# A perceiver block on eight cores: TensorE takes the products of two attention steps at a time

## The chip, the cores and the metric

The kernel runs on the 8 cores of one Trainium2 chip (two dies of four cores, 0 to 3 and 4 to 7). Each core computes the same program on its own share: cores 0 to 3 work on the first sequence of the batch, cores 4 to 7 on the second, and nothing is exchanged between them. The metric is device microseconds (us) of the slowest core in one execution. A core has five engines that run side by side and meet at semaphores: TensorE (PE, matrix products into the eight banks of PSUM), VectorE (DVE), ScalarE (ACT), GpSimd (POOL) and SyncE (SP, which starts most transfers).

## What is computed

The reference is six sublayers in a row on a latent of 2 x 256 x 256, with a context of 2 x 4096 x 128. The part that the change touches is the first, a cross-attention of 16 heads of 16 dimensions from 256 latents to 4096 context rows:

```python
Q = (x @ Wq.T).reshape(B, xN, NUM_HEADS, HEAD_DIM)
KV = (z @ Wkv.T).reshape(B, zN, 2, NUM_HEADS, HEAD_DIM)
attn = jnp.einsum('bqhd,bkhd->bhqk', Q, K) * SCALE
attn = jax.nn.softmax(attn, axis=-1)
O = jnp.einsum('bhqk,bkhd->bqhd', attn, V).reshape(B, xN, DIM)
return O @ Wo.T
```

Behind it come a state-space layer, a Fourier mixing layer, a second cross-attention with one head, a self-attention with a sparse choice of queries, and a mixture of eight experts. They are the same before and after the change.

## The kernel before

The kernel is written engine by engine: each engine has its own list of instructions in the order in which it takes them, and semaphores join the lists. No scheduler moves anything.

The 16 heads are taken as 8 pairs (`NP`), one **pass** of `heads_pass(p)` for each (about 20 us), and a pass has 16 **steps** (`STEPS`), each over 256 of the 4096 keys. In a step a head pair has two tiles of 128 keys by 512 (two key tiles of 256 latents), one for each head `j`. The work of a step is spread over the engines like this:

- **Scores** (`scores`, `score_half`): TensorE makes the logits of a step, two products for each head from 49 rows (keys and queries split in high and low parts, and the row maximum as an extra row), the first head in array rows from 0, the second from 64. Each tile goes to one of three PSUM banks in turn (`SCORE_BANKS = (4, 5, 6)`).
- **Exponentials**: ScalarE takes each tile from its bank and writes `exp` of it into `probs`, a ring of 8 tiles (line 647). It signals `p_ready`.
- **Values** (`values`): TensorE multiplies the exponentials of a step by the values of both heads (four products of 17 columns, all into bank 7, `PV_BANK`), adding up over the pass. It signals `pv_done`.
- **Maxima** (`max_half`): the softmax of the next pass needs the row maxima ahead of time, so during pass p TensorE also makes the logits of pair p+1 the other way round (one unit of 128 latents by 512 keys for both heads in each step) into two pairs of banks, and VectorE reduces each unit to its row maxima (`mxp`, line 1319).

With a unit of maxima at hand, `scores` sets its products in between, head by head. Each head first waits in `score_free` until ScalarE has emptied the bank that its tile gets, which is that of the tile three before it:

```python
for j in range(2):
    score_free(pe, p, st, j)
    score_half(p, st, j, 0)
    max_half(*unit, 1 - j, last=j == 1)
    score_half(p, st, j, 1).then_inc(s("s_ready"), 1)
```

Scores run two steps ahead of the values: at step st TensorE takes the scores of st + 2 and then the values of st. The tiles are numbered in the order of `SCORE_ORDER`. At step 13 (`TURN_STEP`) the maxima of the next pass are turned into a row (`max_turn`, four products of one column into the next score bank, which counts as a tile in `SCORE_ORDER`), and ScalarE copies that row into the queries (`max_row`) before the exponentials of step 15. After the first exponential of step 1 of a pass, ScalarE also copies the finished sums of the pass before out of bank 7 (`o_raw`, line 651), which waits for its last `values`. In pass 1, after the values of steps 1, 5, 9 and 13 (`KEY_STEPS`), TensorE projects a part of the keys of the later passes (`project_late_k`), ScalarE and VectorE split it, and SP stores it. In the last pass there are no more maxima, and `scores` waits for both banks before it starts.

Of the kernel before, what the change touches and what calls it, by code (L numbers as in the profile page):

```python
# [34 lines left out]
NP = H // 2  # L35
KT = S // P
STEPS = KT // 2
# [12 lines left out]
LEAD, TURN_STEP, MORE_UNITS = 5, STEPS - 3, (2, 6)  # L50
KEY_STEPS = (1, 5, 9, 13)
GATHER_STEP, OUT_STEP = 5, 11
# [17 lines left out]
def perceiver(nc, a):  # L70
    ctx = ExitStack()
    with ctx:
# [183 lines left out]
        def s(name):  # L256
            if name not in sems:
                sems[name] = ctx.enter_context(nc.semaphore(name))
            return sems[name]
# [15 lines left out]
        def keys_at(p, st):  # L275

            return [KEY_STEPS.index(st)] if p == 1 and st in KEY_STEPS else []

        def units_at(p, st):

            n = UNITS * p + st + LEAD
            if p == 0:
                n = 3 + st + sum(m < st for m in MORE_UNITS)
            at = range(n, n + 1 + (p == 0 and st in MORE_UNITS))
            return [(1 + n // UNITS, n % UNITS) for n in at if n < UNITS * (NP - 1)]
# [19 lines left out]
        def score_free(engine, *entry):  # L305

            at = SCORE_ORDER.index(entry) - 3
            if at >= 0:
                held = SCORE_ORDER[at]
                if len(held) == 1:  # L310
                    engine.wait_ge(s("nm_row"), 2 * (held[0] + 1))
                else:
                    engine.wait_ge(s("p_ready"), tile_of(*held) + 1)
# [442 lines left out]
        def _(pe):  # L756
# [47 lines left out]
            def max_half(p, un, j, last):  # L804

                c, qt = units_of(un)
                r = HP * j
                if not last:
                    if p == 0 and un == 0:
                        pe.wait_ge(s("q0_in"), 16 * 6)  # L810
                        pe.wait_ge(s("ones_row"), 2)
                        pe.wait_ge(s("nm_zero"), 2)
                    if p == 1 and un == 0:
                        pe.wait_ge(s("q_in"), 16 * 8)
                        pe.wait_ge(s("ones_row"), 4)
                    if un % (2 * QT) == 0:
                        pe.wait_ge(s(f"ks_in{p % 2}{c // 2}"), stack_counts(p))
                    max_free(pe, p, un)
                ins = mm(ps[:, max_bank(p, un) + j, :], q_stack[r:r + RS, p, qt * P:(qt + 1) * P],
                         k_stack[r:r + RS, p % 2, c * PK:(c + 1) * PK])  # L820
                if last:
                    ins.then_inc(s("mx_ready"), 1)

            def max_unit(p, un):
                for j in (1, 0):
                    max_half(p, un, j, last=j == 0)

            def max_turn(p):

                pe.wait_ge(s("nm_ready"), p + 1)
                score_free(pe, p)
                for c in range(2 * QT):
                    ins = mm(ps[0:1, score_bank(p), c * P:(c + 1) * P], nm_t[:, c:c + 1], ident_r)
                ins.then_inc(s("nmt_ready"), 1)
# [24 lines left out]
            def values(p, st):  # L860
                if st == 0 and p >= 1:

                    pe.wait_ge(s("o_evac"), p)
                pe.wait_ge(s("p_ready"), tile_of(p, st, 1) + 1)
                for bk in range(2):
                    for j in range(2):
                        r, kt = RP * (2 * j + bk), 2 * st + bk
                        ins = mm(ps[r:r + VW, PV_BANK, 0:L], v_all[:, kt, 2 * p + j, :],
                                 probs[:, tile_of(p, st, j) % PRING, bk * L:(bk + 1) * L], st == 0, st == STEPS - 1)
                ins.then_inc(s("pv_done"), 1)  # L870
# [22 lines left out]
            def next_scores(p, st, unit=None):  # L893

                if st < STEPS or p + 1 < NP:
                    scores(p + st // STEPS, st % STEPS, unit)
                elif unit is not None:
                    max_unit(*unit)

            def heads_pass(p):  # L900
                for st in range(STEPS):
                    if p + 1 < NP and st == TURN_STEP:
                        max_turn(p + 1)
                    units = units_at(p, st)
                    next_scores(p, st + 2, units[0] if units else None)
                    values(p, st)
                    for unit in units[1:]:
                        max_unit(*unit)
                    for c in keys_at(p, st):
                        project_late_k(c)  # L910
                    if p == NP - 1 and st == GATHER_STEP:
                        gather_heads(0)
                    if p == NP - 1 and st == OUT_STEP:
                        out_product(0)

            pe.wait_ge(s("wkv_in"), 16)
# [222 lines left out]
            for k in range(8 * QT):  # L1139

                unit, hq, qt = k // 2, k // (2 * QT), (k // 2) % QT
                c, q = hq // 2, slice(qt * P, (qt + 1) * P)
# [503 lines left out]
```

## Time and profile before

| what | before |
|---|---|
| median of 3 runs | 421.18 us (420.89 to 422.71) |
| profiled execution | 421.08 us, of which the slowest core's span (core 6) is 419.4 us |
| spans of the other cores | 408.8 to 418.3 us |
| PE busy | 384.1 us (92%) |
| DVE busy | 289.3 us (69%) |
| ACT busy | 211.5 us (50%) |
| POOL busy | 74.7 us (18%) |
| line 1319, maxima on DVE | 128 instructions, 1223 ns each on the mean |
| line 647, exponentials on ACT | 256 instructions, 599 ns each on the mean |

The span runs from a core's first to its last instruction; 1.7 us of the profiled execution lie around it. PE stands for matrix products, PEld for the loading of weights into TensorE, which can run beside a product. A busy engine in such a table is an average over stages with different limits, and an instruction counts as busy while it drains. The heads fill the stretch from about 49 to 225 us of the span, some 42% of it.

### The profile page before, as it was taken

To read this page: it belongs to the slowest core of one execution; us is meant where nothing else is said; L and a number is where in the kernel's file an instruction comes from. 1 tells how busy PE (TensorE), PEld (TensorE's weight loads), DVE (VectorE), ACT (ScalarE), POOL (GpSimd) and SP (SyncE) were. 2 spreads that over 40 slices of the span, in tenths; PEclk is the share of its full clock that TensorE was granted. 3 is DMA by queue.
4 is the path that set the end of the run, shared out by engine and by line. 5 is a ranking of instruction groups with operands and counts; after the bars stand their busy time and mean duration, and the time that the engine had idled before them with its cause. 6 is when DMAs were issued, how large, how long until landed. Compare 5 with 4: busy or idle time off the path is not lost.

```text
span 419.4 us, 7544 instructions; the slowest of 8 cores (408.8 to 419.4 us)
## 1 busy us (share of the span) xinstructions
PE 384.1 (92%) x2916; PEld 236.6 (56%) x2916; DVE 289.3 (69%) x403; ACT 211.5 (50%) x410; POOL 74.7 (18%) x97
## 2 busy tenths in 40 slices
PE   1899898888899999999988898998998999999996
PEld 0455544434355555555533475447888997974553
DVE  6369797747579999999922168996597765923231
ACT  1433676646479899899898733210304315322200
POOL 8850000000097000000000005772000004300000
PEclk9989998969779999999999999999999889999999
DMA  7477696336512398983000099400910000091000
GB/s 197 125 162 133 104 201 126 90 123 205 172 46 86 91 273 226 244 223 101 2 2 0 13 320 326 197 2 6 349 47 2 0 2 0 7 345 52 0 2 6
DMA packets 16420, 48.28 MB, mean 115 GB/s; under 512 B 3568, under 2 KB 8192, under 8 KB 15232
## 3 DMA queue, kind: packets, MB, share of 16 engines
q1 hardware_dynamic: 14224, 45.80, 38.7%
q10 hardware_dynamic: 2160, 2.00, 1.9%
q8 instruction: 23, 0.38, 0.4%
q14 instruction: 13, 0.11, 0.1%
HBM read 37.33 MB, written 7.14 MB: 106 GB/s over the span
## 4 chain that ended last, share of the span: by engine, by line
PE 64%; issue 10%; SPq 10%; DVE 7%; ACT 4%; DMA 3%; POOL 1%; ACTq 1%; POOLq 0%; DVEq 0%
PE ps L758 62%; SPq L361 6%; ACT probs L647 3%; DVE h_st L1401 3%; DVE ps L1395 2%; SPq L352 2%; DMA ct_raw<-in_ctxT 2%; PE ps L1234 1%; DMA k_stack<-k_parts 1%; ACTq L614 1%; SPq L416 1%; POOL rstd L469 1%; PE ps L774 0%; DVE stats L1288 0%; SPq L369 0%
## 5 line engine op out<-in xcount | busy, mean ns | idle before, releaser
L1319 DVE TENSOR_REDUCE mxp<-ps 128x2 f32<-128x1024 f32 x128 | 153.6, 1223 | 16.4 <-PE ps L758 15.5
L647 ACT ACTIVATE probs<-ps 128x512 f32<-128x512 f32 x256 | 137.6, 599 | 23.5 <-PE ps L758 14.2
L758 PE MATMUL ps<-q_stack,k_stack 49*128 49x256 f32 x512 | 96.3, 318 | 10.4 <-ACT probs L647 7.5
L758 PEld LDWEIGHTS ps<-q_stack,k_stack 49*128 49x128 f32 x512 | 63.6, 193 | 67.7 <-ACT probs L647 56.2
L758 PE MATMUL ps<-k_stack,q_stack 49*128 49x512 f32 x256 | 93.5, 471 | 2.1 <-DMA k_stack<-k_parts 1.5
L758 PE MATMUL ps<-probs,v_all 128*17 128x256 f32 x1024 | 84.0, 402 | 0.2 <-ACT probs L647 0.2
L758 PEld LDWEIGHTS ps<-k_stack,q_stack 49*128 49x128 f32 x256 | 45.1, 191 | 8.8 <-issue 3.6
L469 POOL TENSOR_TENSOR rstd<-mv,minus_half 128x2 f32<-128x2 f32 x6 | 4.4, 726 | 171.6 <-DVE mv L1291 171.6
L758 PE MATMUL ps<-ct_raw,w_kv 128*128 128x512 f32 x32 | 18.3, 701 | 10.5 <-DMA ct_raw<-in_ctxT 8.5
L758 PEld LDWEIGHTS ps<-probs,v_all 128*17 128x17 f32 x1024 | 17.2, 96 | 18.7 <-issue 1.7
L544 POOL TENSOR_TENSOR hc<-h_st,c_bc 128x256 f32<-128x256 f32 x31 | 21.8, 722 | 17.2 <-DVE h_st L1401 10.4
L530 POOL TENSOR_TENSOR ct_hi<-ct_raw,one_col 128x1024 fp32r<-128x1024 f32 x4 | 7.6, 1892 | 87.8 <-DMA k_parts<-k_lo 87.8
L758 PE MATMUL ps<-hc,ident 128*128 128x256 f32 x64 | 21.3, 426 | 1.9 <-POOL hc L544 1.0
L705 ACT ACTIVATE p<-p 128x512 f32<-128x512 f32 x16 | 10.0, 632 | 25.1 <-DVE p L1460 25.1
L1331 DVE RECIPROCAL xn<-ps 128x128 f32<-128x128 f32 x4 | 3.8, 951 | 24.8 <-PE ps L758 24.8
L1401 DVE TENSOR_TENSOR_SCAN h_st<-a_dec,ps 128x256 f32<-128x256 f32 x32 | 20.2, 674 | 0.5
L758 PE MATMUL ps<-w_kv,ct_raw 128*128 128x256 f32 x64 | 19.0, 428 | 0.4 <-DVE k_lo L1306 0.4
L758 PE MATMUL ps<-p,ctxN 128*128 128x256 f32 x64 | 17.9, 414 | 1.2 <-ACT p L705 1.2
L598 ACT ACTIVATE v_all<-ps 128x512 f32<-128x512 f32 x16 | 9.6, 598 | 15.3 <-PE ps L758 15.1
L758 PEld LDWEIGHTS ps<-ct_raw,w_kv 128*128 128x128 f32 x32 | 6.5, 224 | 18.8 <-issue 16.7
L687 ACT ACTIVATE c_bc<-ps 128x256 f32<-128x256 f32 x16 | 6.0, 383 | 21.8 <-POOL hc L544 19.4
L758 PEld LDWEIGHTS ps<-hc,ident 128*128 128x128 f32 x64 | 9.8, 188 | 10.5 <-POOL hc L544 9.9
(265 smaller groups left out, 545.8 us busy)
## 6 DMA issues: line engine op xcount, KB each, us to landing
w<-in_w SPq DMA_DIRECT2D x8, 2048.0 KB, 15.6
k_stack<-k_parts SPq DMA_DIRECT2D x48, 128.0 KB, 3.1
k_stack<-k_parts SPq DMA_DIRECT2D x48, 64.0 KB, 3.4
ct_raw<-in_ctxT SPq DMA_DIRECT2D x8, 256.0 KB, 8.2
k_stack<-k_hi SPq DMA_DIRECT2D x32, 64.0 KB, 2.3
k_parts<-k_hi SPq DMA_DIRECT2D x4, 512.0 KB, 2.7
k_parts<-k_lo SPq DMA_DIRECT2D x4, 512.0 KB, 3.6
w_all<-in_packed SPq DMA_DIRECT2D x2, 1006.0 KB, 7.8
```

The source lines that it names most:

```text
L352: sp.dma_start(kd[rows_of, hl, c * CK:(c + 1) * CK], f32(part[P // 2 if m == 0 else 0:, c, :])).then_inc(s(f"k_out{c}"), 16)
L361: sp.dma_start(f32(k_stack[r:r + DH, p, c * CK:(c + 1) * CK]), f32(part[dims:dims + DH, c, :])).then_inc(s(f"ks_in{p}{c}"), 16)
L469: pool.tensor_tensor(rstd, mv[:, :, 1:2].rearrange("p h a -> p (h a)"), minus_half, ALU.pow).then_inc(s("ln_rstd"), 1)
L530: pool.tensor_tensor(ct_hi[:, part], ct_raw[:, part], one_col.to_broadcast([P, CK]), ALU.mult).then_inc(s("ct_parts"), 1)
L544: pool.tensor_tensor(hc[:, k % 4, :], h_st[:, k % 4, :], c_bc[:, n % 2, :], ALU.mult).then_inc(s("hc_ready"), 1)
L598: act.activation(v_all[:, 2 * v:2 * v + 2, :, 0:DH], ps[:, value_bank(v), :].rearrange("p (k h d) -> p k h d", k=2, d=DH), ACT.Copy).then_ ...
L647: act.activation(probs[:, g % PRING, :], ps[:, score_bank(p, st, j), :], ACT.Exp, scale=SCALE).then_inc(s("p_ready"), 1)
L705: act.activation(p4[:, k % 4, :], p4[:, k % 4, :], ACT.Exp).then_inc(s("p4_ready"), 1)
L758: return pe.matmul(out, lhsT, rhs, start=start, stop=stop, skip_group_check=True)
L1319: dve.tensor_reduce(mxp[:, p % 2, :, qt, c:c + 1], ps[:, bank:bank + 2, :], AX.X, ALU.max).then_inc(s("mx_used"), 1)
L1395: dve.tensor_tensor(b_in, u, ps[:, n % 2, 0:L].unsqueeze(1).to_broadcast([P, KF, L]), ALU.mult).then_inc(s("b_used"), 1)
L1401: dve.tensor_tensor_scan(h_st[:, k % 4, :], a_dec[:, c, n:n + 1].to_broadcast([P, L]), b_in[:, c, :], 0.0, ALU.mult, ALU.add).then_inc(s(" ...
```

## The change

The loop over steps in `heads_pass` goes in twos. TensorE takes the scores of two steps (with the turn of the maxima and the units of maxima that belong to them), and after them the values of two steps; the later parts (`project_late_k`, `gather_heads`, `out_product`) follow the second. What each product computes, which bank it uses, what it waits for and what it signals stay the same, and so do the lists of all other engines.

```diff
             def heads_pass(p):
-                for st in range(STEPS):
-                    if p + 1 < NP and st == TURN_STEP:
-                        max_turn(p + 1)
-                    units = units_at(p, st)
-                    next_scores(p, st + 2, units[0] if units else None)
-                    values(p, st)
-                    for unit in units[1:]:
-                        max_unit(*unit)
-                    for c in keys_at(p, st):
+                for st in range(0, STEPS, 2):
+
+                    for ahead in range(2):
+                        if p + 1 < NP and st + ahead == TURN_STEP:
+                            max_turn(p + 1)
+                        units = units_at(p, st + ahead)
+                        next_scores(p, st + ahead + 2, units[0] if units else None)
+                        for unit in units[1:]:
+                            max_unit(*unit)
+                    for ahead in range(2):
+                        values(p, st + ahead)
+                    for c in [c for ahead in range(2) for c in keys_at(p, st + ahead)]:
                         project_late_k(c)
-                    if p == NP - 1 and st == GATHER_STEP:
+                    if p == NP - 1 and st == GATHER_STEP - 1:
                         gather_heads(0)
-                    if p == NP - 1 and st == OUT_STEP:
+                    if p == NP - 1 and st == OUT_STEP - 1:
                         out_product(0)
```

TensorE's list in the middle of a pass, before the change: the values of one step, the scores of a step (`ps<-q_stack,k_stack`) with its unit of maxima (`ps<-k_stack,q_stack`), and the values of the next.

```order
L758 MATMUL ps<-probs,v_all 17x256 [waits p_ready]
L758 MATMUL ps<-probs,v_all 17x256 x3
L758 MATMUL ps<-q_stack,k_stack 128x256 [waits p_ready]
L758 MATMUL ps<-k_stack,q_stack 128x512 [waits mx_used,ks_in12]
L758 MATMUL ps<-q_stack,k_stack 128x256
L758 MATMUL ps<-q_stack,k_stack 128x256 [waits p_ready]
L758 MATMUL ps<-k_stack,q_stack 128x512
L758 MATMUL ps<-q_stack,k_stack 128x256
L758 MATMUL ps<-probs,v_all 17x256 [waits p_ready]
L758 MATMUL ps<-probs,v_all 17x256 x3
```

The same place of TensorE's list after the change:

```order
L758 MATMUL ps<-q_stack,k_stack 128x256
L758 MATMUL ps<-q_stack,k_stack 128x256 [waits p_ready]
L758 MATMUL ps<-k_stack,q_stack 128x512
L758 MATMUL ps<-q_stack,k_stack 128x256
L758 MATMUL ps<-q_stack,k_stack 128x256 [waits p_ready]
L758 MATMUL ps<-k_stack,q_stack 128x512 [waits mx_used,ks_in12]
L758 MATMUL ps<-q_stack,k_stack 128x256
L758 MATMUL ps<-q_stack,k_stack 128x256 [waits p_ready]
L758 MATMUL ps<-k_stack,q_stack 128x512
L758 MATMUL ps<-q_stack,k_stack 128x256
L758 MATMUL ps<-probs,v_all 17x256 [waits p_ready]
L758 MATMUL ps<-probs,v_all 17x256 x3
```

The values that stood between two steps of scores have moved behind the second one, where they are followed by the values of the next step.

At the turn of the maxima (`ps<-ident_r,nm`) in a pass, TensorE's list before the change:

```order
L758 MATMUL ps<-probs,v_all 17x256 [waits p_ready]
L758 MATMUL ps<-probs,v_all 17x256 x3
L758 MATMUL ps<-ident_r,nm 1x128 [waits p_ready,nm_ready]
L758 MATMUL ps<-ident_r,nm 1x128 x3
L758 MATMUL ps<-q_stack,k_stack 128x256 [waits p_ready]
L758 MATMUL ps<-k_stack,q_stack 128x512 [waits mx_used]
L758 MATMUL ps<-q_stack,k_stack 128x256
L758 MATMUL ps<-q_stack,k_stack 128x256 [waits p_ready]
L758 MATMUL ps<-k_stack,q_stack 128x512
L758 MATMUL ps<-q_stack,k_stack 128x256
L758 MATMUL ps<-probs,v_all 17x256 [waits p_ready]
L758 MATMUL ps<-probs,v_all 17x256 x3
```

And after the change, from the end of the scores of step 14 on:

```order
L758 MATMUL ps<-q_stack,k_stack 128x256
L758 MATMUL ps<-ident_r,nm 1x128 [waits p_ready,nm_ready]
L758 MATMUL ps<-ident_r,nm 1x128 x3
L758 MATMUL ps<-q_stack,k_stack 128x256 [waits p_ready]
L758 MATMUL ps<-k_stack,q_stack 128x512 [waits mx_used]
L758 MATMUL ps<-q_stack,k_stack 128x256
L758 MATMUL ps<-q_stack,k_stack 128x256 [waits p_ready]
L758 MATMUL ps<-k_stack,q_stack 128x512
L758 MATMUL ps<-q_stack,k_stack 128x256
L758 MATMUL ps<-probs,v_all 17x256 [waits p_ready]
L758 MATMUL ps<-probs,v_all 17x256 x3
```

The values of step 12 no longer stand ahead of the turn, so the turn and the scores of step 15 follow those of step 14 directly. ScalarE's list has the same rows as before.

## Rows read from the trace of the kernel before

**Rows 1.** Spans and mean granted TensorE clock: first and slowest core.

```profile
core 0: 408.8 us, clock 0.983
core 6: 419.4 us, clock 0.958
```

**Rows 2.** Chain that ended last, in order of time: start us, us, what.

```profile
63.73 4.01 DMA k_stack<-k_parts
...
110.58 101.17 PE ps L758 x1042
```

**Rows 3.** TensorE's loads of weights, one step: start us, us, what, [idle before <-releaser].

```profile
126.10 0.18 PEld L758 LDWEIGHTS ps<-q_stack,k_stack 49*128 49x128 f32 x1 [0.42 <-ACT probs L647]
...
126.77 0.13 PEld L758 LDWEIGHTS ps<-probs,v_all 128*17 128x17 f32 x8
127.33 0.18 PEld L758 LDWEIGHTS ps<-q_stack,k_stack 49*128 49x128 f32 x1 [0.42 <-ACT probs L647]
```

**Rows 4.** TensorE's products with values around the same step.

```profile
125.78 0.40 PE L758 MATMUL ps<-probs,v_all 128*17 128x256 f32 x4
...
126.77 0.63 PE L758 MATMUL ps<-probs,v_all 128*17 128x256 f32 x8
```

**Rows 5.** ScalarE's two exponentials of the same step.

```profile
126.65 0.60 ACT L647 ACTIVATE probs<-ps 128x512 f32<-128x512 f32 x1
...
127.14 0.59 ACT L647 ACTIVATE probs<-ps 128x512 f32<-128x512 f32 x1
```

**Rows 6.** VectorE's maxima: from 49 us on, and around the same step.

```profile
49.48 10.27 DVE L1319 TENSOR_REDUCE mxp<-ps 128x2 f32<-128x1024 f32 x9 [0.43 <-PE ps L758]
...
125.65 3.67 DVE L1319 TENSOR_REDUCE mxp<-ps 128x2 f32<-128x1024 f32 x3
```

**Rows 7.** TensorE's loads ahead of pass 0, where steps 0 and 1 follow directly.

```profile
48.71 0.18 PEld L758 LDWEIGHTS ps<-q_stack,k_stack 49*128 49x128 f32 x1 [1.09 <-ACT v_all L598]
...
49.90 0.18 PEld L758 LDWEIGHTS ps<-q_stack,k_stack 49*128 49x128 f32 x1 [0.43 <-ACT probs L647]
```

**Rows 8.** TensorE's loads in pass 6, second head's products and the values behind.

```profile
195.42 0.18 PEld L758 LDWEIGHTS ps<-k_stack,q_stack 49*128 49x128 f32 x1
...
195.85 0.13 PEld L758 LDWEIGHTS ps<-probs,v_all 128*17 128x17 f32 x8
```

**Rows 9.** TensorE's loads at the turn of the maxima, pass 4.

```profile
173.50 0.20 PEld L758 LDWEIGHTS ps<-ident_r,nm 128*1 128x1 f32 x4 [0.42 <-issue]
173.83 0.18 PEld L758 LDWEIGHTS ps<-q_stack,k_stack 49*128 49x128 f32 x1
```

**Rows 10.** Copies of the finished sums, 67 to 217 us: busy us, mean ns | idle before.

```profile
L651 ACT ACTIVATE o_raw<-ps 128x256 f32<-128x256 f32 x6 | 2.3, 384 | 1.9 <-PE ps L758 1.9
```

**Rows 11.** TensorE's loads in the last pass, which has no maxima.

```profile
221.97 0.33 PEld L758 LDWEIGHTS ps<-q_stack,k_stack 49*128 49x128 f32 x4 [0.66 <-ACT probs L647]
...
223.22 0.22 PEld L758 LDWEIGHTS ps<-q_stack,k_stack 49*128 49x128 f32 x2 [0.65 <-ACT probs L647]
```

**Rows 12.** TensorE's loads after a late key projection, pass 1.

```profile
101.53 0.18 PEld L758 LDWEIGHTS ps<-q_stack,k_stack 49*128 49x128 f32 x1 [1.46 <-ACT probs L647]
...
101.96 0.13 PEld L758 LDWEIGHTS ps<-probs,v_all 128*17 128x17 f32 x8
```

**Rows 13.** TensorE's loads of one step at granted clock 0.50.

```profile
112.81 0.28 PEld L758 LDWEIGHTS ps<-q_stack,k_stack 49*128 49x128 f32 x1 [0.83 <-ACT probs L647]
...
114.95 0.28 PEld L758 LDWEIGHTS ps<-q_stack,k_stack 49*128 49x128 f32 x1 [0.83 <-ACT probs L647]
```

**Rows 14.** Busy us by stretch (count), PEclk, DMA: last of three at clock 0.50, sum.

```profile
110.80:121.00 10.20, 10.20 (x70) 5.07 (x68) 5.51 (x6) 6.22 (x13) 4.78 (x3) 0.50 0.38 141
sum 20.40, PE 20.40 PEld 9.60 DVE 11.40 ACT 10.99 POOL 4.78; mean PE 6.80 PEld 3.20 DVE 3.80 ACT 3.66 POOL 1.59
```

**Rows 15.** Busy us by stretch of core 6 in the heads, same columns.

```profile
122.00:202.00 80.00, 80.00 (x912) 43.44 (x907) 77.99 (x68) 72.56 (x141) 11.15 (x6) 1.00 0.61 164
202.00:222.00 20.00, 18.03 (x209) 8.67 (x207) 10.12 (x10) 18.00 (x35) 0.00 (x0) 1.00 0.01 2
```

## The prediction

> **What bounds the kernel now.** I read the spans first: core 6 sets the time with 419.4 us, core 0 needs 408.8, and the slower core has the lower granted clock, 0.958 against 0.983 [rows 1]. Then the chain of waits: of the heads it holds one unbroken stretch of TensorE, 101.17 us from 110.58 on [rows 2]. So every microsecond that TensorE's list gains or loses there moves the end. Behind the heads nothing waits for a fixed moment, so I let a change of the heads pass on in full.
>
> Then one step in the middle of a pass, from the loads of weights [rows 3]. Scores and maxima start at 126.10, values at 126.77, the next scores at 127.33: 0.67 us and 0.56 us, a step of 1.22. Two labels mislead here. The idle 0.42 us of the loads is put down to an exponential, but those of this step end at 127.25 and 127.73 [rows 5], and the load at 127.33 needs one of the step before, long done. TensorE is simply passing the values through the array, where nothing is left to load. And VectorE is busy for 77.99 of 80 us [rows 15], which looks like the bound. Yet nine maxima back to back take 10.27 us [rows 6], so one follows the other after (10.27 - 1.23) / 8 = 1.13 us, while in the middle of a pass it is (3.67 - 1.23) / 2 = 1.22. VectorE waits 0.09 us for TensorE in each step. ScalarE starts the second exponential 0.49 us after the first [rows 5], so it needs 0.98 us of the 1.22. TensorE's list is the bound, VectorE stands 0.09 us behind it.
>
> **What the order gives and takes.** Two steps cost 2 x 1.22 = 2.44 us now. In the new order TensorE goes from scores to scores and from values to values once in two steps, which saves the passage between the two kinds. But the second step's scores now start without values in between, and their second head needs the bank that holds the first tile of the step just made, which ScalarE must first empty. The values stand behind that wait in TensorE's list although their exponentials are ready.
>
> The size of the wait can be read: ahead of pass 0 the scores of steps 0 and 1 already follow each other directly. The first load of step 0 is at 48.71, the load that waits for its first exponential at 49.90, and the loads are idle for 0.43 us ahead of it [rows 7]. That is 1.19 us from the start of one step to the second head of the next. The step in the middle says the same: exponential starts 0.55 us after the first load, lasts 0.60, together 1.15 [rows 3, 5], and some 0.04 us for the signal. From such a second head to the first load of values it is 0.43 us (195.42 to 195.85) [rows 8]. Values of one step with the way back to scores take 0.56 [rows 3]. The values of another step add their pure length: eight products span 0.63 us and four of them 0.40, so a half starts 0.23 after the one before [rows 4], and a step of values is two halves, 0.46. The sum for two steps is 1.19 + 0.43 + 0.56 + 0.46 = **2.64 us, 0.20 more than 2.44**. Its least sure term is the 0.46, as two steps of values never follow each other in this trace. If the second set paid a passage of its own it would be 0.56, and a pair 2.74; less than 0.42 (two halves of 0.21) I see no reason for, which gives 2.60. The other engines fit into 2.64: VectorE 2 x 1.13 = 2.26, ScalarE 4 x 0.49 = 1.96.
>
> **How many pairs.** Passes 0 to 6 have 56 pairs of steps. Up to 67.7 us the chain runs through SP and a transfer of keys that lands after 4.01 us [rows 2], and TensorE waits for it whatever it did before; the five or so pairs of pass 0 ahead of it (5 x 0.20 = 1.0 us) cost nothing, unless they lose more than TensorE waits there; if so, the 1.0 is the bound. Two steps of that stretch make a second unit of maxima, which stays with its step: 0. About 5 more pairs run at a granted clock of 0.50, that is 1.2 GHz: 20.4 us in three stretches [rows 14], with steps of 2.14 us [rows 13]. There TensorE's own work doubles and with it the saving, while the exponential keeps its 0.60. I take -0.2 for such a pair, between -0.6 (the saving doubled, no longer wait) and +0.2.
> 46 pairs x 0.20 = 9.2; 5 x -0.2 = -1.0.
>
> **Ends of the passes**, seven of them. The turn counts as a tile, so the scores of step 15 need both exponentials of step 14: the first head waits until 1.19 and the second for the exponential 0.49 later [rows 5], so this pair loses another 0.49. The turn itself, 0.33 us now [rows 9], hides in that wait. ScalarE's copy of the finished sums (0.38 us) [rows 10] needs the last values of the pass. These now come behind the scores of step 1, so the copy holds up the second exponential of step 1 and through it the scores of step 3: by 0.3 us, from adding the durations above. Now the copy costs some 0.1, since it waited 1.9 us in six times without TensorE standing for all of it. Net: 0.49 + 0.33 - 0.33 - 0.1 to 0.2, about 0.3 each, bounds 0 and 0.8. Seven give 2.1.
>
> **Last pass.** Without maxima, scores wait for both banks at once, so the step is now 223.22 - 221.97 = 1.25 us, a loop over the exponential [rows 11]. In twos it is 1.25 + 0.46 to the values + 0.46 + 0.56 = 2.73 against 2.50: six pairs x 0.23, and 0.1 at the end, 1.5.
>
> **Late keys**, four times in pass 1: TensorE waits 1.46 us for ScalarE, which copies the keys ahead of an exponential that the next scores need [rows 12]. The values at 101.96 stand behind that wait. The same tile waits for the same exponential in the new order, so the 1.46 stays: 0, bounds -0.3 and +0.3 each. The edits at `GATHER_STEP` and `OUT_STEP` keep these products behind the second step of the same two: 0. ScalarE, VectorE and SP keep their lists, and SP's loads of keys for the passes ahead follow the scores of their quarter with a pass to spare: 0.
>
> **Sum**, against the profiled execution's own 421.08 us (span 419.4 and 1.7 around it; the median of the runs is 421.18, so no correction): 421.08 + 9.2 - 1.0 + 2.1 + 1.5 = 432.9, say **433 us**.
>
> **The rivals.**
> *The passages win (faster).* If the wait at the second head is hidden, a pair falls by the 0.43 us of idle loads [rows 7] to 2.21, and VectorE's 2.26 becomes the bound: -0.18 a pair, 46 x -0.18 = -8.3, with passes' ends and the last pass at 0, and -1 at the low clock: 412 us. It decides where the first exponential is done before the second step's second head, some 0.75 us after the start instead of 1.19. For it speaks the 0.42 that a load now seems to lose in every step; against it the only place where two steps follow each other, where the wait stands in the trace. 4%.
> *The two cancel.* The wait would have to be 0.20 shorter, that is, the exponential's tile to be finished 0.2 us earlier than in rows 7. Then only the passes' ends and the last pass are left, 421 to 424 us: 6%.
> *The clock falls more often.* TensorE now stands still for half a microsecond in one piece in each pair, in pass 1 for longer. A pair at 1.2 GHz costs 2 x 2.14 - 0.2 - 2.64 = 1.44 more than at 2.4. If the slowest core is at 0.50 for 40 us instead of 20, that is 5 more pairs, +7: 440 us. Against it: in the last pass the loads are idle for 0.65 us in each step of 1.25 [rows 11], and the granted clock stays at 1.00 [rows 15]. 15%.
> *The clock falls less often*, on the slowest core, as core 0 with 0.983 shows that it can [rows 1]: 5 pairs x -1.44 = -7, 426 us. 13%.
>
> **How the numbers follow.** The forecast itself, 429 to 437 by the bounds on values and passes' ends, has 62%. The range takes in both clock cases: 425 to 441. About 0.5%, some 2 us, is what a measurement of this kernel tells from no change. Slower by more than that is the forecast with the clock cases, 62 + 15 + 13 = 90%, less a small part at the edge and with half of the cancelling case: 0.91; within it 0.05; faster 0.04.
>
> **What would show it.** Steps at full clock should come in twos of 2.64 us: loads of scores, a gap of some 0.45 us put down to an exponential ahead of the second step's second head, then two sets of values 0.46 apart. VectorE's maxima should stand idle for 0.3 to 0.4 us in every second step, and a pass, now 16 x 1.22 with 0.33 for the turn and some 0.2, or 20.0 us, should take 20.0 + 8 x 0.20 + 0.3 = 21.9. The last pass should lose 1.5 us. I would be wrong if that gap is missing or under 0.25 us, if two sets of values cost more than 1.1 us, or if the low clock's share of the heads doubles or vanishes.

## The result, and the profile after

| | before | after |
|---|---|---|
| median of the runs | 421.03 us (4 runs) | 444.71 us (4 runs) |
| ratio after / before, 95% interval | | 1.0489 (1.0407 to 1.0572) |
| profiled execution | 421.08 us | 442.67 us |
| span of the slowest core | 419.4 us (core 6) | 440.9 us (core 5) |

The change is slower, by about 20.6 us (1.0489 x 421.03 = 441.6 us); the prediction had said 433, with a range up to 441. The ratio leaves out runs in which one die was disturbed, the medians do not, so the time after is told from the ratio and the profiled execution.

The page of the profile after: span, busy time (us, share, instructions), TensorE's granted clock in 40 slices (tenths), the shares of the chain of waits, and the maxima and exponentials.

```profile
span 440.9 us, 7544 instructions; the slowest of 8 cores (431.4 to 440.9 us)
...
PE 394.7 (90%) x2916; PEld 247.2 (56%) x2916; DVE 288.1 (65%) x403; ACT 208.3 (47%) x410; POOL 74.8 (17%) x97
...
PEclk9999869988899999999995559799999999999999
...
PE 70%; ACT 9%; issue 9%; DVE 8%; DMA 2%; POOL 1%; ACTq 1%; POOLq 0%; SPq 0%; DVEq 0%
...
L1322 DVE TENSOR_REDUCE mxp<-ps 128x2 f32<-128x1024 f32 x128 | 152.2, 1222 | 26.9 <-PE ps L758 25.9
L647 ACT ACTIVATE probs<-ps 128x512 f32<-128x512 f32 x256 | 134.2, 601 | 46.8 <-PE ps L758 46.0
```

VectorE and ScalarE do the same work in the same time for each instruction, but now stand idle for 26.9 and 46.8 us ahead of these lines, nearly all of it for TensorE (before: 16.4 and 23.5 in all). The row PEclk holds what I had not forecast: three slices at 5, that is 1.2 GHz, from 231 to 264 us, where the heads end. Spans and clock of the fastest and the slowest core, which answer to [rows 1]:

```profile
core 3: 431.4 us, clock 0.956
...
core 5: 440.9 us, clock 0.930
```

**A pair of steps at full clock**, core 5, TensorE's loads of weights (start us, us, what, [idle before <-releaser]); this answers to [rows 3]:

```profile
150.85 0.18 PEld L758 LDWEIGHTS ps<-q_stack,k_stack 49*128 49x128 f32 x1 [0.35 <-ACT probs L647]
...
151.29 0.56 PEld L758 LDWEIGHTS ps<-probs,v_all 128*17 128x17 f32 x16
152.28 0.18 PEld L758 LDWEIGHTS ps<-q_stack,k_stack 49*128 49x128 f32 x1 [0.42 <-ACT probs L647]
...
153.47 0.18 PEld L758 LDWEIGHTS ps<-q_stack,k_stack 49*128 49x128 f32 x1 [0.43 <-ACT probs L647]
```

From the first scores (152.28) to the second step's second head it is 1.19 us with 0.43 us idle, as in [rows 7]; from such a head to the values 0.44 (150.85 to 151.29), and two steps of values with the way back take 0.99 (151.29 to 152.28). The pair takes 1.19 + 0.44 + 0.99 = 2.62 us, where two steps took 2.44. VectorE's maxima in the same stretch, two by two with a gap, where [rows 6] had none:

```profile
150.43 2.36 DVE L1322 TENSOR_REDUCE mxp<-ps 128x2 f32<-128x1024 f32 x2 [0.25 <-PE ps L758]
153.05 2.36 DVE L1322 TENSOR_REDUCE mxp<-ps 128x2 f32<-128x1024 f32 x2 [0.26 <-PE ps L758]
```

**Where the 21.5 us are.** From the last value product of the first step of a pass to that of the next, slowest core before (6) and after (5), us:

| stretch | before | after | difference |
|---|---|---|---|
| up to pass 0 | 51.7 | 53.7 | +2.0 |
| pass 0 | 25.0 | 26.8 | +1.8 |
| passes 1 and 2 | 61.8 | 63.2 | +1.4 |
| passes 3 to 6 | 80.3 | 87.4 | +7.1 |
| pass 7 | 19.0 | 30.1 | +11.1 |
| behind the heads | 181.5 | 179.7 | -1.8 |

Half of the loss lies in the last pass, the shortest and the only one without maxima. (On core 6 before, by this table, the heads end 238 us into the span, not at about 225 as the section on the time before has it.) Busy us by stretch (count) of TensorE, its loads, VectorE, ScalarE and GpSimd, then granted clock, DMA share, GB/s, in this stretch on cores 3 and 5:

```profile
core 3: us, PE busy (x) PEld busy (x) DVE busy (x) ACT busy (x) POOL busy (x), PEclk, DMA share, GB/s
235.00:255.00 20.00, 15.57 (x185) 7.85 (x186) 2.40 (x4) 12.88 (x27) 0.00 (x0) 0.91 0.01 1
...
core 5: us, PE busy (x) PEld busy (x) DVE busy (x) ACT busy (x) POOL busy (x), PEclk, DMA share, GB/s
235.00:255.00 20.00, 16.91 (x123) 7.77 (x116) 2.40 (x4) 8.70 (x17) 0.00 (x0) 0.50 0.00 1
```

On core 5 TensorE is granted 0.50 through the whole 20 us, that is 1.2 GHz, and gets through 123 products where core 3 gets through 185. Six of the eight cores spend 24 to 28 us of the last pass at this level and need 28.3 to 30.1 us for it; cores 3 and 6 spend 3 us at it and need 20.9 and 21.0. Before, all eight cores kept 1.00 and needed 19.0. Loads of a pair there, core 5:

```profile
243.07 0.53 PEld L758 LDWEIGHTS ps<-q_stack,k_stack 49*128 49x128 f32 x4 [1.04 <-ACT probs L647]
...
247.21 0.53 PEld L758 LDWEIGHTS ps<-q_stack,k_stack 49*128 49x128 f32 x4 [1.04 <-ACT probs L647]
247.96 0.15 PEld L758 LDWEIGHTS ps<-probs,v_all 128*17 128x17 f32 x8 [0.22 <-issue]
```

A pair takes 247.21 - 243.07 = 4.14 us. On a core that holds its clock there it is 2.70, as the second run below shows.

The low clock is not confined to the last pass. In passes 0 to 2 the eight cores are at 1.2 GHz for 12 to 48 us, before for 3 to 24. Core 6, which held its clock in the last pass, has the 48, where it had 20 before, and its span is 439.2 us, 1.7 less than that of core 5. Its passes 0 to 2 after the change:

```profile
52.00:136.00 84.00, 75.55 (x543) 41.13 (x541) 51.46 (x46) 45.15 (x85) 6.91 (x4) 0.72 0.43 121
```

### The profile page after: what moved, and what is told of

Same layout as the page of the kernel before. It is cut to its first block, busy times and chain, and to the rows that moved or that the text cites. A ratio compares the mean times of both kernels' runs of the same rounds, so it can differ in the third digit from the quotient of the medians.

```text
span 440.9 us, 7544 instructions; the slowest of 8 cores (431.4 to 440.9 us)
## 1 busy us (share of the span) xinstructions
PE 394.7 (90%) x2916; PEld 247.2 (56%) x2916; DVE 288.1 (65%) x403; ACT 208.3 (47%) x410; POOL 74.8 (17%) x97
## 3 DMA queue, kind: packets, MB, share of 16 engines
q1 hardware_dynamic: 14224, 45.80, 38.1%
## 4 chain that ended last, share of the span: by engine, by line
PE 70%; ACT 9%; issue 9%; DVE 8%; DMA 2%; POOL 1%; ACTq 1%; POOLq 0%; SPq 0%; DVEq 0%
PE ps L758 68%; ACT probs L647 8%; DVE mxp L1322 2%; DMA ct_raw<-in_ctxT 2%; DVE h_st L1404 2%; DVE ps L1398 1%; PE ps L1237 1%; DVE k_lo L1309 1%; ACTq L614 1%; POOL rstd L469 1%; PE ps L774 0%; DVE stats L1291 0%; POOL hc L544 0%; ACT xnT L570 0%; POOL qm_lo L556 0%
## 5 line engine op out<-in xcount | busy, mean ns | idle before, releaser
L1322 DVE TENSOR_REDUCE mxp<-ps 128x2 f32<-128x1024 f32 x128 | 152.2, 1222 | 26.9 <-PE ps L758 25.9
L647 ACT ACTIVATE probs<-ps 128x512 f32<-128x512 f32 x256 | 134.2, 601 | 46.8 <-PE ps L758 46.0
L758 PE MATMUL ps<-q_stack,k_stack 49*128 49x256 f32 x512 | 104.2, 338 | 21.2 <-ACT probs L647 14.7
L758 PEld LDWEIGHTS ps<-q_stack,k_stack 49*128 49x128 f32 x512 | 67.6, 206 | 71.9 <-ACT probs L647 55.8
L758 PE MATMUL ps<-k_stack,q_stack 49*128 49x512 f32 x256 | 98.8, 487 | 1.8 <-DVE mxp L1322 1.7
L758 PE MATMUL ps<-probs,v_all 128*17 128x256 f32 x1024 | 78.4, 431 | 0.0
L758 PEld LDWEIGHTS ps<-probs,v_all 128*17 128x17 f32 x1024 | 25.4, 103 | 26.5 <-issue 7.4
L544 POOL TENSOR_TENSOR hc<-h_st,c_bc 128x256 f32<-128x256 f32 x31 | 21.9, 723 | 18.4 <-DVE h_st L1404 13.5
L705 ACT ACTIVATE p<-p 128x512 f32<-128x512 f32 x16 | 10.1, 632 | 22.9 <-DVE p L1463 22.9
L758 PE MATMUL ps<-w_kv,ct_raw 128*128 128x256 f32 x64 | 17.5, 401 | 0.6 <-DVE k_lo L1309 0.6
L758 PE MATMUL ps<-p,ctxN 128*128 128x256 f32 x64 | 16.0, 380 | 1.2 <-ACT p L705 1.2
L687 ACT ACTIVATE c_bc<-ps 128x256 f32<-128x256 f32 x16 | 6.0, 384 | 23.1 <-POOL hc L544 12.0
L758 PEld LDWEIGHTS ps<-hc,ident 128*128 128x128 f32 x64 | 11.6, 213 | 8.9 <-POOL hc L544 6.9
```

What stands on the lines that cost most here:

```text
L544: pool.tensor_tensor(hc[:, k % 4, :], h_st[:, k % 4, :], c_bc[:, n % 2, :], ALU.mult).then_inc(s("hc_ready"), 1)
L647: act.activation(probs[:, g % PRING, :], ps[:, score_bank(p, st, j), :], ACT.Exp, scale=SCALE).then_inc(s("p_ready"), 1)
L687: act.activation(c_bc[:, n % 2, :], ps[:, 2 + n % 2, 0:L], ACT.Copy).then_inc(s("c_bc_ready"), 1)
L705: act.activation(p4[:, k % 4, :], p4[:, k % 4, :], ACT.Exp).then_inc(s("p4_ready"), 1)
L758: return pe.matmul(out, lhsT, rhs, start=start, stop=stop, skip_group_check=True)
L1322: dve.tensor_reduce(mxp[:, p % 2, :, qt, c:c + 1], ps[:, bank:bank + 2, :], AX.X, ALU.max).then_inc(s("mx_used"), 1)
```

## The experiments

Two theories were set against each other, for two losses. For the steps with maxima: the loss is the wait of the second step's scores for a bank that the exponential must empty, or it is something else in the new order (two sets of values in a row, say). For the last pass: the loss is the clock, which falls because TensorE's pauses are gathered, or it is something of the work itself.

**1. Where the loss lies: pass by pass.** The loop was kept in both forms, and a condition chose between them:

```diff
+            def heads_pass(p):
+                (pass_in_twos if p < NP - 1 else pass_in_ones)(p)      # e1_last_in_ones
+                (pass_in_twos if p == NP - 1 else pass_in_ones)(p)     # e2_only_last_in_twos
+                (pass_in_twos if 1 < p < NP - 1 else pass_in_ones)(p)  # e6_middle_in_twos
```

> Passes 0 to 6 in twos as in the changed kernel, the last pass in single steps as before. Theory (the wait for an exponential costs 0.2 us a pair, and the rest of the loss is the granted clock that falls to 0.50 only when the last pass goes in twos): passes 2 to 6 stay at 21.7 us each, the last pass is back at 19 to 19.5 us with granted clock 1.00, the whole 430 to 434 us. Rival (the clock falls late in the heads because the passes before it ran in twos): the last pass stays at 26 us or more on most cores, the whole 438 or more.

> Passes 0 to 6 in single steps as before, the last pass in twos. Theory: passes 2 to 6 stay at 20.0 us, the last pass takes 20.5 us where the clock holds and 26 to 30 on the cores where it falls to 0.50, which most do, so the whole is 428 to 432 us. Rival (the clock falls because of the passes before): the last pass takes 20.5 to 21 us everywhere, the whole 422 to 423.

> Only passes 2 to 6 in twos, passes 0, 1 and 7 in single steps. Theory (wait and clock are separate terms): passes 2 to 5 take 21.75 us each, 1.7 more than before, the low clock has the share that it has in the kernel before, the whole 427 to 431 us. Rival (the low clock of the first passes does not depend on their order): passes 0 to 2 show as much low clock as in the changed kernel, 35 us or more on the slowest core, the whole 434 or more.

| us | median | ratio (95%) | passes 3 to 5, each | last pass |
|---|---|---|---|---|
| last pass in ones | 436.34 | 1.0346 (1.0252 to 1.0440) | 21.8 | 19.1 on all cores |
| only the last in twos | 430.64 | 1.0292 (1.0222 to 1.0361) | 20.0 | 19.4 to 31.1 |
| passes 2 to 6 in twos | 428.55 | 1.0283 (1.0113 to 1.0452) | 21.8 | 19.1 to 19.2 |

With passes 0 to 6 as before, the last pass alone costs 2.9%: five cores fell again, three held their clock but for 3 us at most. Cores 5 and 7 of that run:

```profile
222.00:236.00 14.00, 11.69 (x92) 5.36 (x88) 2.40 (x4) 6.41 (x13) 0.00 (x0) 0.50 0.00 0
...
222.00:236.00 14.00, 10.23 (x124) 5.62 (x128) 2.41 (x4) 9.80 (x19) 0.00 (x0) 1.00 0.01 2
```

On core 7, which held, the loads show the pair that was forecast at 2.73 us:

```profile
218.68 0.30 PEld L758 LDWEIGHTS ps<-q_stack,k_stack 49*128 49x128 f32 x4 [0.42 <-ACT probs L647]
219.93 0.33 PEld L758 LDWEIGHTS ps<-q_stack,k_stack 49*128 49x128 f32 x4 [0.95 <-ACT probs L647]
220.39 0.56 PEld L758 LDWEIGHTS ps<-probs,v_all 128*17 128x17 f32 x16
221.38 0.30 PEld L758 LDWEIGHTS ps<-q_stack,k_stack 49*128 49x128 f32 x4 [0.42 <-ACT probs L647]
```

It takes 1.25 + 0.46 + 0.99 = 2.70. Core 5 needs 21.8 + 31.1 us for passes 6 and 7, core 7 21.6 + 19.4 = 41.0, where 39.3 had been needed before. So the order costs 1.7 us there, and the fall of the clock up to 12 more. The first run, with the last pass back in ones, keeps the clock in the last pass on all eight cores; the two of its runs that the ratio goes by took 432.03 and 434.15, at the upper edge of the expected 430 to 434. The last pass alone and the other seven alone cost more together (2.9% and 3.5%) than both at once (4.9%): the time is that of the slowest core, and it need not be the same core in both. Passes 2 to 6 alone came to the expected 427 to 431 us, though with a wide interval. The low clock in passes 0 to 2 lasted 10 to 24 us there, as in the kernel before, so the rival of 35 and more fell.

**2. Is it the wait for the exponential?** In the next two half of the exponentials is left out, in twos and in the order of before: the instruction takes half as many columns, and the values read that half twice (that line is not shown):

```diff
-                        act.activation(probs[:, g % PRING, :], ps[:, score_bank(p, st, j), :], ACT.Exp, scale=SCALE
+                        act.activation(probs[:, g % PRING, 0:L], ps[:, score_bank(p, st, j), 0:L], ACT.Exp, scale=SCALE
```

> The changed kernel with half the exponentials left out: ScalarE takes 256 of the 512 columns of each tile, and the values read that half twice, so all products stay. Theory: the exponential falls from 0.60 to 0.38 us, the wait at the second head by the same 0.22, two steps go from 2.61 to 2.39 us and the passes 3 to 6 from 21.75 to about 20 us each, as the order in single steps has. Rival (the pair is bound by TensorE's own products or by VectorE): two steps stay at 2.6 us.

> The kernel before (single steps) with half the exponentials left out in the same way. Theory (single steps are bound by TensorE's own list, the exponential is covered by the values in between): steps with maxima stay at 1.22 us and passes 3 to 6 at 20.0 us; only the last pass, whose step is a loop over the exponential, gets shorter, by up to 3 us. Rival (the exponential is on the path in both orders): the passes fall by some 2 us each, as they did in twos.

Measured: in twos a ratio of 0.9929 (0.9834 to 1.0024), with 417.07 us in the profiled run; in ones 412.25 us in one run. Passes 3 to 5 take 19.8 us in both, against 21.8 and 20.0 with the whole exponential. So ones gain 0.2 a pass from it and twos 2.0. Loads of a pair, core 2, in twos with half the exponential:

```profile
155.91 0.18 PEld L758 LDWEIGHTS ps<-q_stack,k_stack 49*128 49x128 f32 x1 [0.42 <-ACT probs L647]
...
156.61 0.18 PEld L758 LDWEIGHTS ps<-k_stack,q_stack 49*128 49x128 f32 x1 [0.17 <-issue]
...
157.33 0.56 PEld L758 LDWEIGHTS ps<-probs,v_all 128*17 128x17 f32 x16
158.32 0.18 PEld L758 LDWEIGHTS ps<-q_stack,k_stack 49*128 49x128 f32 x1 [0.42 <-ACT probs L647]
...
168.11 0.18 PEld L758 LDWEIGHTS ps<-q_stack,k_stack 49*128 49x128 f32 x1 [0.42 <-ACT probs L647]
```

ScalarE's exponential of the pair's first tile, and then TensorE's loads from just behind its end on:

```profile
156.46 0.38 ACT L647 ACTIVATE probs<-ps 128x256 f32<-128x256 f32 x1 [1.01 <-PE ps L758]
...
156.90 0.18 PEld L758 LDWEIGHTS ps<-q_stack,k_stack 49*128 49x128 f32 x1
```

The second step's second head now starts 156.90 - 155.91 = 0.99 us after the pair's first load, 0.20 earlier than the 1.19 of above, and this pair takes 158.32 - 155.91 = 2.41, 0.21 less than 2.62. The wait was thus the whole loss of a pair. It is not gone, though: the head still starts 0.06 us behind the end of the exponential (156.46 + 0.38), with hardly any idle time of the loads left to show it; the idle 0.17 us stands ahead of the second step's maxima. The five pairs from 155.91 to 168.11 take 2.44 us each on the mean, as two steps did before. So the order gives nothing yet with the shorter wait, and what it would give with none is not shown. The Trainium skill, page "TensorEngine Tiling (Array Packing)", section "Key Properties", says that a change of mode drains TensorE; the values agree with that (0.99 us for two steps where one takes 0.56). The scores of two steps, with the wait in them, take 1.42 us here, more than 2 x 0.67, and eat the gain up.

**3. What holds the clock in the last pass?** Three products of 128 columns that nothing reads, then one, were set into TensorE's gap ahead of the second step's scores:

```diff
+            def fill(n):
+                for _ in range(n):
+                    mm(ps[:, 3, L:L + P], ident, ident)
...
+                        if ahead == 1 and (p == NP - 1 and st + 3 < STEPS or p == NP - 2 and st >= 12):
+                            pe.wait_ge(s("mx_used"), UNITS * (NP - 1))
+                            fill(3)     # e10_fill_one: fill(1), and st < 10 in the last pass
```

In the first of the two the extra products reach into a step in which the same bank takes the sums of `out_product`, so that part of the output is changed there.

> The changed kernel, with three extra products of 128 columns on TensorE (into a bank that nothing reads there) ahead of the second scores of every two steps in the last pass and at the end of pass 6, where TensorE stands waiting for an exponential. Theory: the granted clock stays at 1.00 through the last pass, which takes 20.5 to 21.5 us on all cores in place of 26 to 30, the whole 430 to 435 us although TensorE has more to do. Rival (the last pass is long for another reason, or the extra work lies on the path): the last pass stays at 26 us or more, the whole 441 or more.

> The changed kernel with fills, but with one extra product instead of three in every two steps of the last pass and the end of pass 6. Theory (it is how much TensorE does there that counts): the clock falls in the last pass on some cores, fewer than the six of eight of the changed kernel. Rival (any product in the gap breaks it up, and that is enough): granted clock 1.00 in the last pass on all cores, 19.4 to 19.5 us.

Core 6 of either, in the last pass:

```profile
228.00:245.00 17.00, 16.51 (x192) 10.55 (x193) 2.40 (x4) 13.39 (x26) 0.00 (x0) 1.00 0.01 2
```

```profile
234.00:250.00 16.00, 13.27 (x154) 7.41 (x156) 2.40 (x4) 11.31 (x21) 0.00 (x0) 1.00 0.00 2
```

With three the last pass takes 19.5 us on all eight cores, with one 19.4, and the granted clock is 1.00 throughout. The order in twos is the same, and TensorE has more to do, yet the pass is 9 to 11 us shorter than on the six cores after the change, and shorter than the 20.5 to 21.5 us expected. So it was the clock, and one product of 128 columns in each pair up to step 10 held it; the idea that it takes several fell. The Trainium skill, page "TensorE: Matmul & The Clock Gate", section "What's actually happening", says that the low level is where TensorE rests and that activity lifts it; these runs agree. The whole times are 439.8 us, ratio 1.0443 (1.0354 to 1.0532), and 432.3 us, ratio 1.0280 (1.0223 to 1.0337). The first is above the expected 430 to 435, its profiled execution with 434.59 is not. In the profiled execution of either, the slowest core, 6, had some 30 us of passes 0 and 1 at 1.2 GHz: the low clock of the early passes stays, so the whole gains less than the last pass does.

**4. Is a thinner last pass enough for the fall?** In the kernel before, one short instruction of ScalarE ahead of the first exponential of each step slows the last pass to about the pace of twos, without gathering TensorE's pauses:

```diff
+                        if p == NP - 1 and j == 0:
+                            act.activation(warm, v_all[:, 0, 0, DH:VW], ACT.Copy)
```

> The kernel before, with one short extra instruction on ScalarE ahead of the first exponential of each step of the last pass, which slows its loop without adding or moving anything on TensorE. Theory one (the clock falls because the products come in groups of two steps): the last pass grows by 14 times the extra instruction, 1.5 to 3.5 us, at granted clock 1.00 on all cores. Theory two (it falls because TensorE has less to do per microsecond, whatever the order): a step of 1.35 us or more is as thin as two steps of 2.70, and the clock falls to 0.50 in the last pass on some cores, where steps then take 1.6 us and more.

The step became 1.34 us instead of 1.25, beside 2.70 / 2 = 1.35 in twos; the pass grew by 1.0 us, less than the 1.5 to 3.5 expected. Cores 0 and 5:

```profile
216.00:236.00 20.00, 16.56 (x190) 7.53 (x190) 2.41 (x4) 16.75 (x44) 0.00 (x0) 1.00 0.01 2
...
216.00:236.00 20.00, 18.56 (x165) 7.73 (x162) 2.40 (x4) 14.33 (x38) 0.00 (x0) 0.69 0.01 1
```

Seven cores kept the clock (20.0 us), core 5 was at 1.2 GHz for 11 us and needed 23.1. The time was 422.47 us, ratio 1.0022 (0.9964 to 1.0080). At the same pace, then, twos fell on five or six cores and ones on one. That speaks for the pauses in one piece as the larger part and the thinner pace as a smaller one, but one profiled execution of each order does not prove it, and the line between the two stays open.

**5. The same for the waits of passes 0 and 1.** Behind each late key projection TensorE stands for up to 1.46 us [rows 12], in both kernels, and the clock falls there too. Five products were set into that wait, in the changed kernel (with the fills of the last pass) and in the one before:

```diff
+                        if j == 0 and (p, st) in ((1, 4), (1, 8), (1, 12), (2, 0)):
+                            for _ in range(5):
+                                mm(ps[:, max_bank(*unit), 0:P], ident, ident)
```

> The changed kernel with extra products where TensorE stands waiting: three of 128 columns in every two steps of the last pass up to step 10 and in steps 12 to 15 of pass 6, and five after the first head's scores in the step behind each late key projection. Theory (standing still lets the clock fall, the wait itself costs 0.2 us a pair): no low clock in the last pass and less in pass 1, under 20 us on the slowest core, the whole 428 to 433 us, so that 8 to 12 us over the kernel before remain for the wait. Rival (the extra products do not hold the clock in pass 1): pass 1 stays at 40 us and more on all cores, the whole 434 or more.

> The kernel before with five extra products of 128 columns after the first head's scores in the step behind each of the four late key projections, where TensorE waits 1.2 to 1.5 us for an exponential behind a copy. Theory (this standing still is what lets the clock fall in passes 1 and 2 of the kernel before): pass 1 takes 35 to 36 us on all cores where it took 36 to 40.5, the slowest core gains 4 to 8 us, the whole 412 to 417 us. Rival (the clock falls there for another reason, as the transfers or the long waits of VectorE): pass 1 stays at 36 to 40 us, or grows by up to 2, and the whole at 418 to 423.

From 76 or 80 us on: core 6 of before, core 0 with the fills in ones, core 5 after the change, core 5 with the fills in twos.

```profile
76.00:112.00 36.00, 30.16 (x226) 14.31 (x226) 22.16 (x21) 20.46 (x38) 0.00 (x0) 0.89 0.42 135
```

```profile
76.00:112.00 36.00, 33.92 (x290) 18.68 (x287) 24.18 (x22) 22.03 (x40) 0.00 (x0) 1.00 0.48 161
```

```profile
80.00:120.00 40.00, 34.13 (x237) 17.03 (x239) 23.00 (x21) 20.10 (x37) 0.00 (x0) 0.83 0.42 145
```

```profile
80.00:116.00 36.00, 33.41 (x278) 18.66 (x274) 23.45 (x22) 20.68 (x38) 0.00 (x0) 1.00 0.43 143
```

In ones pass 1 takes 35.8 us on six cores and 37.8 and 38.1 on the other two (before: 35.7 to 40.5); in twos 37.4 or 37.5 on six cores and 39.0 on two (after: 40.5 to 43.8). Without any low clock the order thus costs pass 1 37.5 - 35.8 = 1.7 us. All in all twos with every fill come to 430.5 us, ratio 1.0247 (1.0118 to 1.0377): with the clock held in passes 1 and 7, half of the 20.6 us is gone. What is left is the wait and the low clock of pass 0 (in the profiled run cores 3 and 5 had 20 us of it at 1.2 GHz), against a kernel whose own clock still falls in pass 1. Ones with the fill came to 417.1 us in the median, at the edge of what was expected, ratio 0.9958 (0.9911 to 1.0006), so that a gain of the whole is not shown: three cores still had 3 to 12 us of pass 0 at 1.2 GHz.

**6. A kernel that beats both.** To the kernel before with that fill, three products ahead of the first scores and four ahead of the wait for the last quarter of the next pass's keys in pass 0 were added (behind the wait for their banks, which moves ahead):

```diff
+                    if (p, un) == (1, 12):
+                        for _ in range(4):
+                            mm(ps[:, max_bank(p, un), 0:P], ident, ident)
...
+            for _ in range(3):
+                mm(ps[:, score_bank(0, 0, 0), 0:P], ident, ident)
```

> The kernel before with the five extra products behind each late key projection, and besides three ahead of the first scores and four ahead of the wait for the last quarter of the second pair's keys in pass 0. Theory (TensorE standing still at these places lets the clock fall in pass 0 too): the low clock goes from passes 0 to 2 on nearly all cores, the slowest core stays under 412 us, the whole 411 to 415 us. Rival (the extra products of pass 0 lie on the path, or the clock falls all the same): 416 to 420 us.

Measured: 414.49 us, ratio **0.9876** (0.9819 to 0.9933). Stretch of passes 0 and 1, core 6 of before, then core 4, the slowest one, of this kernel:

```profile
52.00:112.00 60.00, 52.12 (x448) 25.88 (x448) 42.69 (x39) 37.55 (x70) 0.00 (x0) 0.90 0.57 145
```

```profile
52.00:112.00 60.00, 57.19 (x532) 31.71 (x533) 46.98 (x42) 41.21 (x77) 0.00 (x0) 1.00 0.58 164
```

TensorE does more and VectorE and ScalarE get further in the same 60 us (42 maxima for 39, 77 instructions for 70). Seven cores have no low clock in passes 0 to 2; core 0 has 7 us in pass 1. The spans are 406.7 to 412.0 us.

## Why the prediction was wrong, step by step

**What bounds the heads: right.** TensorE's list. It lost in passes 3 to 6 and nothing behind made it good: of the 21.5 us, 1.8 came back behind the heads, which is no more than cores differ there.

**The pair of 2.64 us: right.** 2.62, with 1.19 for the wait, 0.44 and 0.99 (predicted 1.02) behind it. That the wait is its cause is shown by the halved exponential. VectorE stands idle for 0.26 us in each pair, less than the 0.3 to 0.4 forecast. The pass was forecast at 21.9 us and takes 21.8.

**The pair at 1.2 GHz, the passes' ends: right in size.** With maxima a pair at the low clock takes 4.05 us, by 2 x 2.14 - 0.2 it was 4.08. Eight pairs explain 8 x (2.62 - 2.44) = 1.4 of the 1.75 us by which a pass is longer, so its end costs some 0.35; forecast 0.3.

**Late keys at 0: right, as far as the filled kernels of run 5 show it.** Without any low clock pass 1 loses no more than another pass, 1.7 us. Unfilled, its share of low clock grew: 10 to 20 us on the eight cores, before 3 to 14.

**The first five pairs of pass 0, and the second units in them, at 0: wrong, by up to 1.4 us.** The sum had 3 x 0.2 + 0.3 = 0.9 us for the pass. On cores with no low clock in it, it takes 24.0 us (core 1), before 21.7 (cores 1 and 3), so 2.3 more (1.1 against the 22.9 of core 0, the longest at full clock before). I had read the wait for a transfer from the slowest core's chain [rows 2]. Before, cores 0, 4, 5 and 7 need 22.1 to 22.9 us at full clock, so such waits are worth up to 1.2 us there and nothing on cores 1 and 3: they could not hide the loss. The chain of waits after, core 5, in order of time, has VectorE in that place (start us, us, what):

```profile
49.63 2.37 DVE mxp L1322 x2
...
56.35 1.24 DVE mxp L1322
57.63 6.70 PE ps L758 x47
...
64.35 1.24 DVE mxp L1322
```

Here stand the second units of maxima, which I had put at 0. The two pairs with such a unit take 3.70 and 3.76 us on core 1, before 2.09 + 1.22 = 3.31: they lose some 0.42 each where another loses 0.18. Eight pairs at 0.18, two such units at 0.24 more and the end at 0.35 make 2.3.

**The last pass at +1.5: right without the clock, wrong with it. This is the step that failed.** Where the clock holds, passes 6 and 7 lose 1.7 us together. But the sum took the clock for unchanged outside pass 1, and on six cores it fell here: a pair of 4.14 instead of 2.70, for 28 us on core 5, 28 / 4.14 = 6.8 pairs x 1.44 = 9.7 us. With it the sum would be 432.9 + 9.7 = 442.6, and the profiled run is 442.67 (the 2.0 up to pass 0 and the -1.8 behind the heads nearly cancel, and so do +1.8 instead of 0.9 in pass 0 and +8.5 instead of 9.4 in passes 1 to 6). So close a match is luck in part: passes 1 and 2 lost 1.4 us between these two cores, where each loses 1.7 at one clock, as core 6 before had 17 us of low clock in them and core 5 after only 14. The rival "the clock falls more often" had the right mechanism and with 440 us nearly the right time, but it was given 15%. That a pair of the last pass costs the same 1.44 as the rival had for a pair with maxima is luck. In passes 0 to 2 it came true by itself on core 6, with 48 us of low clock and a span of 439.2; so without the fall in the last pass this execution would, by an estimate from that span, still have taken some 440 us. The sign that the prediction named, a doubled share of low clock in the heads, was there: 50 us on core 5, before 20 on core 6. What I held against it was misread: that the loads are idle for 0.65 of 1.25 us in the last pass [rows 11] doesn't make TensorE idle for as long, since products run on while nothing is loaded. Of 16 us of that pass TensorE was busy for 14.04 before, core 6:

```profile
220.00:236.00 16.00, 14.04 (x163) 6.34 (x162) 2.40 (x4) 12.74 (x24) 0.00 (x0) 1.00 0.01 2
```

(The second line of [rows 15], which was named for that clock, ends at 222 us, 3 us into the last pass; the line here shows the rest.) So a pass with short pauses, spread out, was taken as a proof for one in which they are longer and gathered.

**The other rivals.** The passages did not win, even with the wait 0.20 us shorter. The rival's own condition, a first exponential that is done 0.75 us after the start, was met in no run: half an exponential is done after 0.93 us. An estimate from the rows, 2 x 0.67 + 0.99 = 2.33 us for a pair without any wait, is above the 2.26 of the rival's 412 us, so that time seems out of reach; it is not shown. The cancelling case would have needed a shorter wait, which the halved exponential made: its interval holds 1.00.

## What to carry to other kernels

Before work on an in-order engine is grouped to save switches, count the buffers: with three banks the fourth tile waits for a whole exponential, and what could have filled that wait now stands behind it. A pause that is gathered into one piece can also cost the clock, so price each stretch at both levels, and read how busy TensorE is from its products, not from the idle time of its loads. Where TensorE must wait anyway, a product or a few that nobody reads can hold its clock: here that was worth 1.2% on the kernel before, and some 10 us in the last pass of the changed one on six of eight cores.

## What the runs showed that was not expected

- The clock fell in the last pass on six of eight cores although on core 5 its loads were never idle for more than 1.32 us in a piece, and which cores fall differs from run to run: cores 3 and 6 held after the change, cores 2, 4 and 7 with the last pass alone in twos (3 us at most at 1.2 GHz).
- One product of 128 columns per 2.7 us, in the right place, was the difference between a last pass of 28 to 30 us and one of 19.4.
- With half the exponentials left out, the two orders come out alike (2.44 us for two steps, 19.8 for a pass): shortening the wait by 0.20 us took away the loss, but the second head still started right behind the exponential, so what the order by kinds gives without a wait stays open.
